# A fused retention and FFN kernel: 17 products in the down projection, output sums on ScalarE, norm chains over eight tiles, and one scale on GpSimd

## The edit

- The down projection runs 17 products for each tile in place of 18. The last chunk has 64 rows whose weights were zero; now those rows of the high half of h hold the low part of the last 64 columns, and the same rows of the high weights hold the weights of those columns. The sixth product of the low half goes. VectorE writes the low half in two instructions, one of 640 columns and one of 64 rows and 128 columns.
- For tiles 0 to 27 the mean and the variance of the output row are summed by two ScalarE passes over x1 (Copy and Square, each with an accumulator). VectorE's statistics instruction and the aggregation of these tiles go.
- The chain of small instructions for the reciprocal root works on eight tiles at a time (four for tiles 24 to 27 and for 28 to 31), and the normalising passes of ScalarE stand in other bodies.
- The scale of h is computed by GpSimd, between its two products, for all tiles but the last; GpSimd's scaling of x stands ahead of them.

```diff
+        def chain_of(n):
+
+            first = n - n % QUAD - EIGHT - QUAD
+            if n - n % QUAD == QUAD:
+                return 0, range(QUAD - LAG, QUAD), None
+            if first >= 0 and first % EIGHT == 0 and n < TILES:
+                return 1 + first // EIGHT, range(EIGHT), first
...
-                    act.activation(wdown_hi[F_OLD:P, c + 1], src[F_OLD:P, old:BANK], ACT.Copy).then_inc(w_hi_ready, 1)
+                    for rows in (slice(0, F_OLD), slice(F_OLD, P)):
+                        act.activation(wdown_hi[rows, c + 1], src[F_OLD:P, old:BANK], ACT.Copy).then_inc(w_hi_ready, 1)
...
-            def norm_out(n, slot, ready):
-                act.wait_ge(quad_ready, QUAD + ready)
+            def sum_out(n):
+                act.wait_ge(resid2_done, n + 1)
+                act.activation(out_copy[:], x1[:, n], ACT.Copy, scale=-1.0 / (16 * DM), accum_out=out_mean[:, n:n + 1]).then_inc(out_meaned, 1)
+                act.wait_ge(out_meaned, n + 1)
+                act.activation(out_copy[:], x1[:, n], ACT.Square, bias=out_mean[:, n:n + 1], scale=1.0 / 16,
+                               accum_out=out_var[:, n:n + 1]).then_inc(out_summed, 1)
+
+            def norm_out(n, chain):
+                slot = n % EIGHT
+                act.wait_ge(quad_ready, QUAD * (chain + 1))
...
+                if valid(n - 5) and not summed_on_pe(n - 5):
+                    sum_out(n - 5)
...
-                if k == 3 and valid(n - 11) and valid(n):
-                    for slot in (0, 1):
-                        norm_out(n - 11 + slot, slot, n - 7)
-                if k == 0 and valid(n - 12) and valid(n):
-                    for slot in (2, 3):
-                        norm_out(n - 12 + slot, slot, n - 8)
-                if n == TILES + 1:
-                    for slot in (2, 3):
-                        norm_out(TILES - 3 * QUAD + slot, slot, TILES - 2 * QUAD)
+                group, part = divmod(n - EIGHT - QUAD - 3, EIGHT)
+                if 0 <= group < 3 and part < QUAD and n < TILES:
+                    for t in range(2):
+                        norm_out(EIGHT * group + 2 * part + t, 1 + group)
+                if n == TILES:
+                    for t in range(TILES - 14, TILES - 12):
+                        norm_out(t, 3)
+                elif n == TILES + 1:
+                    for t in range(TILES - 12, TILES - EIGHT):
+                        norm_out(t, 3)
                 elif n == TILES + 2:
-                    for slot in range(QUAD):
-                        norm_out(TILES - 2 * QUAD + slot, slot, TILES - QUAD)
+                    for t in range(TILES - EIGHT, TILES - QUAD):
+                        norm_out(t, 4)
                 elif n == TILES + QUAD:
-                    for slot in (0, 1):
-                        norm_out(TILES - QUAD + slot, slot, TILES)
+                    for t in range(TILES - QUAD, TILES - 2):
...
             def h_max(n):
+                need(dve, h_scaled, n)
                 dve.tensor_reduce(h_fp4["amax"][:], over_blocks(h[:, n % 2]), AX.X, ALU.max, apply_absolute_value=True).then_inc(h_fp4["step"], 1)
 
             def h_scale(n, b):
-                need(dve, h_fp4["ready"], n - 1)
                 dve.wait_ge(h_fp4["step"], H_STEPS * n + 1)
-                dve.tensor_scalar(h_fp4["scale"][:, b], h_fp4["amax"][:], 1.0 / FP4_MAX, SCALE_MIN, ALU.mult, ALU.max)
+                if n == TILES - 1:
+                    dve.wait_ge(h_fp4["ready"], n - 1)
+                    dve.tensor_scalar(h_fp4["scale"][:, b], h_fp4["amax"][:], 1.0 / FP4_MAX, SCALE_MIN, ALU.mult, ALU.max)
                 dve.tensor_scalar(h_fp4["inv"][:], h_fp4["amax"][:], -TIE_DOWN / FP4_MAX, -SCALE_MIN * TIE_DOWN,
...
-                    for part in (wdown_hi, wdown_lo):
-                        last = dve.memset(part[0:F_OLD, c + 1].bitcast(F32), 0.0)
+                    last = dve.memset(wdown_lo[0:F_OLD, c + 1].bitcast(F32), 0.0)
                 last.then_inc(w_lo_ready, 1)
 
             def split_h(n, b):
                 dve.wait_ge(hT_hi_ready, n + 1)
                 need(dve, z_done, n - 1)
-                dve.tensor_tensor(hT_lo[:, b], turned_h, hT_hi[:, b].bitcast(F32), ALU.subtract).then_inc(hT_lo_ready, 1)
+                dve.tensor_tensor(hT_lo[:, b, 0:FULL], turned_h[:, 0:FULL], hT_hi[:, b, 0:FULL].bitcast(F32), ALU.subtract)
+                dve.tensor_tensor(hT_hi[0:F_OLD, b, FULL:FC * P], turned_h[F_OLD:P, FULL:FC * P],
+                                  hT_hi[F_OLD:P, b, FULL:FC * P].bitcast(F32), ALU.subtract).then_inc(hT_lo_ready, 1)
...
             def out_stats(n, slot):
-                if summed_on_pe(n):
-                    dve.wait_ge(z_done, n + 1)
-                else:
-                    dve.wait_ge(resid2_done, n + 1)
-                dve.bn_stats(stats2[:, slot], z_at(n) if summed_on_pe(n) else x1[:, n]).then_inc(stats2_done, 1)
+                dve.wait_ge(z_done, n + 1)
+                dve.bn_stats(stats2[:, slot], z_at(n)).then_inc(stats2_done, 1)
...
+            def quad_var(done, slots, first=None):
                 at = among(slots)
+                if first is not None:
+                    dve.wait_ge(out_summed, first + len(slots))
+                    dve.tensor_scalar(quad["var"][:, at], out_var[:, first:first + len(slots)], EPS, None, ALU.add).then_inc(quad_step, 4)
...
+            def quad_shift(done, slots, first=None):
                 at = among(slots)
                 dve.wait_ge(quad_step, done + 12)
+                if first is not None:
+                    dve.scalar_tensor_tensor(quad["shift"][:, at], out_mean[:, first:first + len(slots)], 16.0, quad["rstd"][:, at],
+                                             ALU.mult, ALU.mult).then_inc(quad_ready, QUAD)
...
-                if out:
-                    out_stats(n - 5, (n - 5) % QUAD)
...
-                        quad_moments(n - 5 if first >= 0 else -1, slots)
+                        if first is None:
+                            quad_moments(-1, slots)
...
-                    quad_moments(TILES - 5, slots)
-                    quad_var(done, slots)
+                    quad_var(done, slots, TILES - EIGHT)
...
+            def h_scale(n, b):
+                pool.wait_ge(h_fp4["step"], H_STEPS * n + 1)
+                need(pool, h_fp4["ready"], n - 1)
+                pool.tensor_scalar(h_fp4["scale"][:, b], h_fp4["amax"][:], 1.0 / FP4_MAX, SCALE_MIN, ALU.mult, ALU.max).then_inc(h_scaled, 1)
+
             def rescale_h(n, b):
                 need(pool, hT_done, n - 1)
+                pool.wait_ge(h_scaled, n + 1)
...
+                if valid(n + 2):
+                    rescale_x(n + 2, b)
                 if valid(n - 1) and n < TILES:
                     h_to_unit(n - 1, 1 - b)
-                if valid(n + 2):
-                    rescale_x(n + 2, b)
+                if valid(n - 1) and n < TILES:
+                    h_scale(n - 1, 1 - b)
...
-                parts = [(t[:, b, P * c:P * (c + 1)], w[:, c]) for t, w in
-                         ((hT_hi, wdown_hi), (hT_hi, wdown_lo), (hT_lo, wdown_hi)) for c in range(FC)]
+                parts = [(t[:, b, P * c:P * (c + 1)], w[:, c]) for t, w, chunks in
+                         ((hT_hi, wdown_hi, FC), (hT_hi, wdown_lo, FC), (hT_lo, wdown_hi, FC - 1)) for c in range(chunks)]
```

More of the change, by code:

```diff
@@ L47 @@
 F_OLD = FC * P - FF
+FULL = (FC - 1) * P
 EPS = 1e-5
@@ L77 @@
 QUAD_STEPS = 12
+EIGHT = 2 * QUAD
 def slot(h):
@@ L186, in retention_ffn @@
         h_fp4 = quantiser("h", FF, 2, unit=h_unit, rounder=h_size)
-        h_shifted = sem("h_shifted")
+        h_shifted, h_scaled = sem("h_shifted"), sem("h_scaled")
         xq = sb("xq", [P, 2, DM])
@@ L190, in retention_ffn @@
         xq_lo = sb("xq_lo", [P, 2, KC, P], F32R)
-        stats2 = sb("stats2", [P, QUAD, 6])
-        moments2 = sb("moments2", [P, QUAD, 2])
-        quad = {k: sb(k + "2", [P, QUAD]) for k in ("var", "root", "rsq", "fine", "poly", "rstd", "shift")}
+        stats2 = sb("stats2", [P, EIGHT, 6])
+        moments2 = sb("moments2", [P, EIGHT, 2])
+        out_copy = sb("out_copy", [P, DM], BF16)
+        out_mean = sb("out_mean", [P, TILES])
+        out_var = sb("out_var", [P, TILES])
+        quad = {k: sb(k + "2", [P, EIGHT]) for k in ("var", "root", "rsq", "fine", "poly", "rstd", "shift")}
         ld_const, ld_proj, ld_w4, ld_decay = (sem(s) for s in ("ld_const", "ld_proj", "ld_w4", "ld_decay"))
@@ L229, in retention_ffn @@
         hT_done, hT_hi_ready, hT_lo_ready, z_done = sem("hT_done"), sem("hT_hi_ready"), sem("hT_lo_ready"), sem("z_done")
+        out_meaned, out_summed = sem("out_meaned"), sem("out_summed")
         resid2_done, stats2_done, quad_step = sem("resid2_done"), sem("stats2_done"), sem("quad_step")
@@ L334, in width @@
             return DM * len(tiles_of(n))
+        def chain_of(n):
[4 more added lines that the diff above has]
+                return 1 + first // EIGHT, range(EIGHT), first
+            return None
```

(69 more changed lines are left out.)

## The program it belongs to

```python
# x: (2, 2048, 256); 8 heads; FFN width 704
x = layernorm(x + retention(x))              # first half of the kernel
def fp4_linear(x, w):                        # both sides rounded to FP4 in blocks of 16
    return einsum('bsk,nk->bsn', fp4(x), fp4(w))
def fp4(x):
    scale = maximum(max(abs(block)) / 6.0, 1e-12)
    return GRID[searchsorted(MID, abs(block / scale))] * sign(block) * scale
h = silu(fp4_linear(x, w_gate)) * fp4_linear(x, w_up)
z = fp4_linear(h, w_down)
y = x + z
out = (y - mean(y)) / sqrt(var(y) + 1e-5)    # over the 256 columns
```

## The kernel as it stood

| what | value |
|---|---|
| median of 3 runs | 579.48 us (579.38 to 579.59) |
| the profiled execution's own time | 580.2 us |
| its span in the profile | 578.3 us |
| TensorE products busy | 561.6 us (97% of the span) |
| VectorE busy | 512.8 us (89%) |
| ScalarE busy | 337.3 us (58%) |
| GpSimd busy | 228.6 us (40%) |
| mean granted TensorE clock | 0.997 of full speed |
| TensorE's share of the chain that ended last | 83% |
| VectorE's share of it | 7% |

### One profiled run, no edit

How to read it: one execution, slowest core, us unless ns; L and a number is a source line. 1 busy time by engine, 2 the same in 40 slices (tenths; PEclk the granted TensorE clock), 3 DMA queues, 4 the chain that set the end, 5 groups by cost and what they waited for, 6 DMA issues and landing times.

```text
span 578.3 us, 14061 instructions
## 1 busy us (share of the span) xinstructions
PE 561.6 (97%) x4440; PEld 485.5 (84%) x4440; DVE 512.8 (89%) x1279; ACT 337.3 (58%) x818; POOL 228.6 (40%) x260
## 2 busy tenths in 40 slices
PE   7999999999999999999999999999999999999994
PEld 3778888888888888888888788889999999999983
DVE  6667878999999999899999889999999999888886
ACT  4445766777686677768667754534454555445442
POOL 2211121534334343442534214565654655654420
PEclk9999999999999999999999999999999999999998
DMA  7711210110111011011101000000010100000002
GB/s 206 227 26 41 56 47 12 56 54 1 54 54 36 18 54 51 4 54 54 33 22 36 20 18 2 1 0 2 1 38 1 38 15 25 18 20 19 19 19 92
DMA packets 24983, 22.32 MB, mean 39 GB/s; under 512 B 2025, under 2 KB 21874, under 8 KB 24946
## 3 DMA queue, kind: packets, MB, share of 16 engines
q1 hardware_dynamic: 24130, 20.27, 11.5%
q10 hardware_dynamic: 816, 1.57, 0.9%
HBM read 17.63 MB, written 4.20 MB: 38 GB/s over the span
## 4 chain that ended last, share of the span: by engine, by line
PE 83%; DVE 7%; issue 4%; POOL 2%; DMA 2%; ACT 1%; ACTq 0%; DVEq 0%; POOLq 0%
PE wide_banks L1371 46%; PE wide_banks L1587 10%; PE wide_banks L1442 9%; PE wide_banks L1419 4%; PE wide_banks L1430 3%; PE wide_banks L1559 3%; PE turn L1468 3%; PE turn L1405 2%; PE wide_banks L1455 2%; DVE shared L862 1%; DMA pow_dram<-powers 1%; POOL shared L1332 1%; PE turn L1568 1%; DVE shared L867 1%; DVE shared L684 1%
## 5 line engine op out<-in xcount | busy, mean ns | idle before, releaser
L1337 POOL TENSOR_TENSOR shared<-shared,h_scale 128x704 f32<-128x704 bf16 x31 | 43.1, 1392 | 78.3 <-DVE shared L867 76.0
L1371 PE MATMUL wide_banks<-win_hi,x_hi 128*128 128x512 f32 x192 | 65.5, 423 | 3.4 <-DVE win_lo L945 1.6
L1442 PEld LDWEIGHTS wide_banks<-shared 128*128 128x128 f32 x512 | 62.0, 192 | 2.8
L469 ACT ACTIVATE shared<-opened,rstd 128x64 f32<-128x64 f32 x240 | 63.5, 339 | 1.0
L566 ACT ACTIVATE shared<-wide_banks 128x512 f32<-128x512 f32 x64 | 29.6, 463 | 53.6 <-PE wide_banks L1371 53.1
L1442 PE MATMUL wide_banks<-shared 128*128 128x64 f32 x512 | 60.6, 271 | 0.0
L1371 PE MATMUL wide_banks<-win_hi,x_lo 128*128 128x512 f32 x192 | 60.4, 396 | 0.0
L1371 PE MATMUL wide_banks<-win_lo,x_hi 128*128 128x512 f32 x192 | 60.3, 395 | 0.0
L1371 PE MATMUL wide_banks<-wgu_hi,xq_hi 128*128 128x512 f32 (+1 forms) x192 | 59.7, 392 | 0.6 <-DVE xq_lo L1078 0.6
L435 ACT ACTIVATE shared<-shared 128x704 bf16<-128x704 f32 x32 | 25.3, 791 | 54.7 <-POOL shared L1332 52.3
L1371 PE MATMUL wide_banks<-wgu_lo,xq_hi 128*128 128x512 f32 (+1 forms) x192 | 56.5, 375 | 0.0
(11 more groups left out here) (150 smaller groups left out, 1442.8 us busy)
## 6 DMA issues: line engine op xcount, KB each, us to landing
xf<-in_x_feat SPq DMA_DIRECT2D x32, 128.0 KB, 2.3
tab<-in_tables SPq DMA_DIRECT2D x16, 256.0 KB, 2.8
xt<-in_x_tok SPq DMA_DIRECT2D x32, 128.0 KB, 2.1
out<-x SPq DMA_DIRECT2D x32, 128.0 KB, 1.7
x<-in_w_in ACTq DMA_DIRECT2D x3, 512.0 KB, 5.8
w<-in_w_gu SPq DMA_DIRECT2D x1, 1408.0 KB, 8.6
w<-in_w_down SPq DMA_DIRECT2D x1, 704.0 KB, 9.9
wgu_lo<-pow_dram SPq DMA_DIRECT2D x1, 576.0 KB, 4.8
```

The lines of the kernel that those rows point to most:

```text
L469: last = act.activation(gated[:, b, cols], opened[:, b, cols], ACT.Copy, scale=rstd[:, b, 1 + k:2 + k])
L1337: pool.tensor_tensor(over_blocks(hq[:, b]), over_blocks(h_steps[:, b]), spread(h_fp4["scale"][:, b]), ALU.mult).then_inc(h_fp4["ready"], 1)
L1371: last = pe.matmul(dst, lhs, rhs, start=k == 0, stop=k == len(parts) - 1)
L1442: last = pe.matmul(mixed[:, r, DV * at:DV * (at + 1)], ret[:, slot(k)], vs[:, b, DV * k:DV * (k + 1)], start=False, stop=k >= HEADS - 2, s ...
```

## Timing with the edit

About level: a run takes 0.34% less time than it did.

The changed kernel takes 577.54 us (median of 7 runs, 577.17 to 577.88) against 579.53 us before: a ratio of 0.9966, interval 0.9955 to 0.9976. That is 2.0 us less. The forecast was 575.5 us, with 574.4 to 577.0 as the range, so the direction was right and half of the gain is missing. The span went from 578.3 to 575.6 us, which is more than 2.0 us: the profiled execution of the kernel before was itself 0.7 us above its median (580.2 for 579.53). That execution was 0.5 us behind already at 17 us, after a transfer of 5.76 us that took 5.26 in the changed kernel, and 0.75 us behind when the FFN begins to turn h, 0.6 of it by 339 us, before the FFN's pipeline runs.

A forecast was written before the change was run, and what follows sets the result against it. TensorE was taken to bound the joined FFN at 6.86 us a tile; one product less in 32 tiles gave 579.5 - 3.8 = 575.7 us, and 575.5 with a little relief at the FFN's start, range 574.4 to 577.0.

The forecast's parts named there:

- TensorE is the bound in the joined FFN, 6.86 us a tile: Joined FFN: every piece of the chain between gate-product starts is TensorE's, 6.86 us a tile, busy 40.00 of 40 us.
- One product is 0.119 us: Down projection: 18 products took 2.15 us, so going to 17 saves 0.119 us a tile.
- 32 tiles give 3.8 us: Joined FFN: one product less in each of 32 tiles was to save 3.8 us in all.
- The sum: Whole kernel: 579.5 - 3.8 = 575.7 us, and 575.5 with a little relief at the start of the FFN.
- VectorE falls from 6.7 to under 6.2 us a tile and so can follow 6.74: VectorE in the FFN: loses statistics, scale and half the short chain instructions, gains 0.15 us of split, ending under 6.2 us.
- The moved work has room on ScalarE (1.2 to 1.4 us a tile): ScalarE in the FFN: two passes over 256 columns add 1.2 to 1.4 us a tile on 3.5, which fits.
- The rival named for a slower end: ScalarE: sums ahead of the size pass delay turning h by 0.2 us a tile, costing 6.4 us: 582 us; slower 0.03.
- GpSimd's small scale has room: GpSimd in the FFN: the small scale falls between two products and has room; no time was given.
- The tail comes out at nothing beside its five products: After the last gate and up products: 0.4 us less statistics against 0.3 of splits and 0 to 0.3 of sums, nothing.

## Afterwards

### Why the prediction had the direction right and the size wrong

In what follows the start is the time from the turning of h of tile 0 to that of tile 4, the middle from tile 4 to tile 28, and the tail from tile 28 to the end; 3, 24 and 5 down projections lie in them. The loop of quantisation is GpSimd's product of h with its scale, a small pass and a reciprocal of VectorE, GpSimd's product of the next h with its inverse scale, ScalarE's size pass, and VectorE's shift and rounding passes.

The main cause of the 2.0 us is the down projection's 17 products in place of 18 in the 24 tiles of the middle, where TensorE sets the pace: they took 162.33 us for 164.43. The products could only pay together with what was moved. With the 17 products alone the kernel took 580.3 us (579.83 before on that chip); with the output sums moved to ScalarE and the longer norm chains as well, 579.8 us (579.89 before); with GpSimd's scale and new order on top it is the change, 577.54 us (579.53 before).

The main cause of the missing 1.8 us is that in three places TensorE is not what sets the pace. In the start it is the loop of quantisation, and 0.13 of 0.36 us was gained. In two places in the middle it is the same loop, with GpSimd's rounding of x in it, and 2.10 of 2.88 us was gained. In the tail it is VectorE, and 0.28 us was lost where 0.60 should have been gained.

- *TensorE is the bound in the joined FFN, 6.86 us a tile.* Right where it was read, and not everywhere. Between tiles 1 and 4 the periods were 7.70, 7.15 and 7.17 us before and 7.59, 7.15 and 7.16 after: the loop's. The products saved there brought nothing: with them alone the start went from 26.74 to 27.16 us, with everything but them to 26.17, and with both to 26.61.
- *One product is 0.119 us.* Right: the undisturbed period went from 6.86 to 6.74 us.
- *32 tiles give 3.8 us.* This is the step that failed, with the next and the one on the tail. The sum took every tile to be TensorE's. Counted by stretch, the start gave 0.13 us, the middle 2.10 and the tail -0.28.
- *VectorE falls from 6.7 to under 6.2 us a tile and so can follow 6.74.* Wrong as a reason. In a stretch of 40 us it was busy for 39.02 us before and 38.91 after. Busy time counts waiting too: the small pass behind the block maximum ends just behind GpSimd's product, so it went from 173 ns to 456 when what stood ahead of it was taken away. Taking 0.6 us of work from VectorE made the leg between GpSimd's two products only 0.10 us shorter (0.58 for 0.68), and with the longer split the shortest periods of the loop went from about 6.34 us to 6.28. That would still follow 6.74, but in the middle, in four bodies where GpSimd also rounds the last tiles of x, the shift pass of VectorE takes 1.70 us for 0.88 and the loop's period is 7.1 us or more, twice running. The kernel before has the same passes (1.72 us at 412.84, 420.02, 453.80 and 460.98 us), but TensorE at 6.86 just did not run into them; at 6.74 it does, and two periods of 7.02 and 7.10 us cost the middle most of 0.78 us. With the rounding passes cut to 32 columns the middle took 161.55 us, the full gain, and the kernel 576.18 us.
- *The Trainium skill, page "SBUF — State Buffer", section "Who interferes with whom"* says that a VectorE instruction with two SBUF inputs contends with a GpSimd instruction that reads SBUF, that tensor_scalar can enter a two-port mode and then contends with GpSimd too, and that the one that issues first has the shared ports for its whole instruction while the other is blocked. The trace agrees for VectorE as the later one: the shift pass, with two SBUF inputs, ended 0.75 us after GpSimd's pass had, and the small tensor_scalar 0.04 us after.
- *The moved work has room on ScalarE (1.2 to 1.4 us a tile).* Right. The two passes take 0.42 + 0.19 and 0.51 + 0.19 us, 1.3 in all, and with them cut to 8 columns the kernel took 577.72 us, no less than the 577.54 of the change. The rival named for a slower end, sums that hold up the size pass, did not come about.
- *GpSimd's small scale has room.* Right, and understated. With the scale back on VectorE and GpSimd's old order the kernel took 579.8 us, no faster than the kernel before (579.89 there), and TensorE waited for x 11 times between 380 and 540 us, 4.4 us in all, where in the change it never did. Whether the scale or the order counts for more is open. The prediction gave this part no value, and so its direction was right partly by luck: it did not see that the gain hangs on this part.
- *The tail comes out at nothing beside its five products.* Wrong by 0.9 us against the sum. After the last gate and up products TensorE waits for VectorE, so the products saved there vanish into longer waits (0.34 and 1.11 us before, 0.80 and 1.21 after), and every split is paid at 0.16 us more (0.812 + 0.293 for 0.946). The 0.4 us of statistics gave nothing, since the pass behind them waited for GpSimd instead. With the 17 products alone the tail was as long as with the whole change (27.37 and 27.36 us, 27.08 before). Without the 64-row split in the last three tiles it took 26.42 us and the kernel 576.65.

The two waits of TensorE in the tail, in the kernel before and in the changed one:

```profile
561.51 0.84 PE L1559 MATMUL wide_banks<-ident,shared 128*128 128x128 f32 x6 [0.34 <-DVE win_lo L980]
...
565.62 0.85 PE L1559 MATMUL wide_banks<-ident,shared 128*128 128x128 f32 x6 [1.11 <-DVE win_lo L980]
```

```profile
558.74 0.84 PE L1603 MATMUL wide_banks<-ident,shared 128*128 128x128 f32 x6 [0.80 <-DVE win_hi L1009]
...
562.82 0.84 PE L1603 MATMUL wide_banks<-ident,shared 128*128 128x128 f32 x6 [1.21 <-DVE win_hi L1009]
```

In the tail, from the chain of waits, before and after (the splits, and the pass that waits):

```profile
558.57 0.06 DVE stats L993
558.63 0.19 issue
558.82 0.20 DVE h_scale L852
...
566.46 4.32 PE wide_banks L1587 x36
```

```profile
555.63 0.45 DVE h_scale L881
...
561.54 0.83 DVE win_lo L1008
...
562.38 0.30 DVE win_hi L1009
...
563.67 2.02 PE wide_banks L1631 x17
...
565.74 2.30 PE wide_banks L1631 x17
```

The scale takes 0.45 us, as much as statistics, issue and scale together had on this chain (0.06 + 0.19 + 0.20). The last two down projections of 17 products take 4.32 us, as the two of 18 did: the second begins only at 565.74 us, just behind the end of its split (565.68), and takes 2.30.

The parts also do not add. The 17 products without the rest made the kernel 0.5 us slower (580.3 for 579.83 us): the second split lengthened VectorE's side of the loop, 1.77 us for 1.49 from its reciprocal to the pass behind the splits. The rest without the products made it 0.6 us faster (579.21 us), all in the start of the FFN. Both together gave 2.0.

### What to carry to other kernels

When a kernel's bounding engine is shortened, count by stretch for how many tiles it is the bound, and compare its new period with the loop of the next engine in its worst bodies, not with that engine's busy time. Work taken from an engine that stands in a loop with others counts only if nothing behind it was waiting for another engine: look at when the instruction that follows ends, and at what ends just before it. Where the bounding engine waits, as TensorE does in this tail, each instruction added to the other engine is paid, and products saved return nothing. And where a change has several parts, take them out one by one: here one that the sum held at nothing was needed for 1.8 of the 2.0 us.

### What the runs showed of the hardware that was not expected

- A VectorE instruction can count as busy while it waits for GpSimd: a pass over 44 columns was recorded at 173 ns, 456 ns in the mean and 750 to 770 ns in the first tiles, and the shift pass over 704 columns at 0.88 or 1.70 us, the longer times in each case where a GpSimd product or rounding was running. The small pass ended 0.03 to 0.05 us behind GpSimd's product in every tile between the first and the last, and waits on no semaphore of that product, and with GpSimd's rounding cut to 0.25 us the shift pass was back at 0.89. VectorE's 38.91 us in 40 hid this.
- A ScalarE pass with an accumulator brings a second record, 193 and 187 ns, so that the two sums over 256 columns take 1.3 us and not the 0.92 us of the passes alone.
- GpSimd's scale over 44 columns takes 0.36 us, against 0.20 us on VectorE, and together with GpSimd's new order it was still the better place.
